# A small audio tower on one core: query|key and phase-encoder layers in pairs on the four 64x64 quarters of the array

## The diff under test

A new helper, `quads`, issues four matmuls with 64x64 weights and 64 partitions of input for a pair of tiles. The first tile of the pair (`flip` 0) uses the quarters on the diagonal of the array; the second (`flip` 1) reads the input of half 0 into output partitions 64 to 127 and the other way round, so its halves lie crossed in the bank. The weights are those of the same packed blocks, with only the two diagonal quarters read. Both tiles are claimed ahead of the four matmuls. The pairs are Wq|Wk, qw1|kw1 and qw2|kw2. The readers of the crossed `k` tile swap their halves; in the encoders the crossed first layer (`k1`) is crossed back by the second (`k2`). The PSUM plan and the orders on ScalarE and VectorE follow: queries come ahead of keys.

```diff
@@ -124,14 +124,12 @@
             fill(("cen3", c - 2), 16)
         if live(c - 3):
             fill(("var3", c - 3), 4)
-        if live(c - 6):
-            fill(("q1", c - 6), 6)
         if live(c - 5):
-            fill(("k1", c - 5), 6)
+            fill(("q1", c - 5), 6), fill(("k1", c - 5), 6)
         if c == 7:
             fill(("v3", 0), 5)
     for c in range(CHUNKS):
-        fill(("k2", c)), fill(("q2", c))
+        fill(("q2", c)), fill(("k2", c))
     for c in range(1, CHUNKS):
         fill(("v3", c), 5)
     for s in range(CHUNKS + 4):
@@ -337,6 +335,16 @@
                 mm(ps(t), center_r[:, :], hh[:, c, :], start=True, stop=False)
                 mm(ps(t), center_r[:, :], hlo[:, c, :], start=False, stop=True).then_inc(full(t), 1)
 
+            def quads(straight, crossed):
+
+                for t, _, _, _ in (straight, crossed):
+                    claim(pe, t)
+                for t, weight, x, flip in (straight, crossed):
+                    for h in range(HALVES):
+                        last = mm(ps(t, half[h ^ flip]), w(weight, h * D, D, half[h]), x[half[h], t[1], 0:CW],
+                                  start=True, stop=True)
+                    last.then_inc(full(t), 1)
+
             def variance(i, c):
                 pe.wait_ge(sq_ready[i], c + 1)
                 t = (f"var{i}", c)
@@ -401,9 +409,7 @@
                     c = s - 4
                     pe.wait_ge(w_loaded[1], 16)
                     evacuated(pe, ("cen1", c))
-                    for n, wn in (("q", "Wq"), ("k", "Wk")):
-                        claim(pe, (n, c))
-                        mm(ps((n, c)), w(wn), x1[:, c, 0:CW], start=True, stop=True).then_inc(full((n, c)), 1)
+                    quads((("q", c), "Wq", x1, 0), (("k", c), "Wk", x1, 1))
                 if live(s - 5):
                     c = s - 5
                     pe.wait_ge(constants, CONSTANTS)
@@ -526,20 +532,16 @@
                         centre(3, h2, c - 2)
                 if live(c - 3):
                     variance(3, c - 3)
-                for n, behind in (("q1", 6), ("k1", 5)):
-                    if live(c - behind):
-                        t = (n, c - behind)
-                        evacuated(pe, ("cen3", c - behind))
-                        claim(pe, t)
-                        mm(ps(t), w(n[0] + "w1"), x3[:, c - behind, 0:CW], start=True, stop=True).then_inc(full(t), 1)
+                if live(c - 5):
+                    evacuated(pe, ("cen3", c - 5))
+                    quads((("q1", c - 5), "qw1", x3, 0), (("k1", c - 5), "kw1", x3, 1))
                 if c == 7:
                     values(("v3", 0), x3, "vw")
 
             for c in each:
-                for n, first_layer, src in (("k2", "k1", k1), ("q2", "q1", q1)):
-                    evacuated(pe, (first_layer, c))
-                    claim(pe, (n, c))
-                    mm(ps((n, c)), w(n[0] + "w2"), src[:, c, 0:CW], start=True, stop=True).then_inc(full((n, c)), 1)
+                evacuated(pe, ("q1", c))
+                evacuated(pe, ("k1", c))
+                quads((("q2", c), "qw2", q1, 0), (("k2", c), "kw2", k1, 1))
             for c in range(1, CHUNKS):
                 values(("v3", c), x3, "vw")
 
@@ -678,8 +680,8 @@
 
                     act.wait_ge(constants, CONSTANTS)
                     arrived(act, ("k", c))
-                    f(diag[half[1], c, :, 1, :], ps(("k", c), half[1]).rearrange("p (b t) -> p b t", t=TOK),
-                      ACT.Identity, bias=w("bk", rows=half[1])).then_inc(free(("k", c)), 1)
+                    f(diag[half[1], c, :, 1, :], ps(("k", c), half[0]).rearrange("p (b t) -> p b t", t=TOK),
+                      ACT.Identity, bias=w("bk", rows=half[0])).then_inc(free(("k", c)), 1)
                 if live(s - 5):
 
                     c = s - 5
@@ -749,11 +751,11 @@
             act.preload_act_table(ACT.Tanh)
 
             for c in each:
-                for n, dst in (("k1", k1), ("q1", q1)):
+                for n, dst in (("q1", q1), ("k1", k1)):
                     arrived(act, (n, c))
                     f(dst[:, c, 0:CW], ps((n, c)), ACT.Tanh, bias=w(n[0] + "b1")).then_inc(free((n, c)), 1)
             for c in each:
-                for n, dst in (("k2", kf), ("q2", qf)):
+                for n, dst in (("q2", qf), ("k2", kf)):
                     arrived(act, (n, c))
                     f(dst[:, c, 0:CW], ps((n, c)), ACT.Tanh, bias=w(n[0] + "b2")).then_inc(free((n, c)), 1)
             act.preload_act_table(ACT.Sin)
@@ -914,8 +916,8 @@
                     dve.wait_ge(w_loaded[1], 16)
                     dve.wait_ge(constants, CONSTANTS)
                     arrived(dve, ("k", c))
-                    ts(diag[half[0], c, :, 0, :], ps(("k", c), half[0]).rearrange("p (b t) -> p b t", t=TOK),
-                       w("bk", rows=half[0]), None, ALU.add).then_inc(free(("k", c)), 1)
+                    ts(diag[half[0], c, :, 0, :], ps(("k", c), half[1]).rearrange("p (b t) -> p b t", t=TOK),
+                       w("bk", rows=half[1]), None, ALU.add).then_inc(free(("k", c)), 1)
                 if live(s - 5):
 
                     c = s - 5
@@ -1071,7 +1073,7 @@
             layer1_values(0)
 
             for c in each:
-                for n, folded, dst in (("k2", k_folded, kf), ("q2", q_folded, qf)):
+                for n, folded, dst in (("q2", q_folded, qf), ("k2", k_folded, kf)):
                     evacuated(dve, (n, c))
                     stt(out=dst[:, c, 0:CW], in0=dst[:, c, 0:CW], scalar=w("fold"), in1=dst[:, c, 0:CW],
                         op0=ALU.mult, op1=ALU.min).then_inc(folded, 1)
```

## The program it belongs to

```python
def attention(x):                       # x: [b, n, 64]
    q = x @ Wq + bq                     # 64 x 64 weights
    k = x @ Wk + bk
    v = x @ Wv + bv
    score = softmax(einsum('bnd,bmd->bnm', q, k) / 64)
    ...

def encode_phase(x, w1, b1, w2, b2):    # once for keys, once for queries
    h = tanh(einsum('bld,ed->ble', x, w1) + b1)            # 64 -> 64
    return tanh(einsum('bld,kd->blk', h, w2) + b2) * pi    # 64 -> 32

def phase_attention(x):
    key_phase, query_phase = encode_phase(x, kw1, ...), encode_phase(x, qw1, ...)
    value = einsum('bld,ed->ble', x, vw) + vb
    # cos and sin of both phases, causal sums over l of cos|sin(key) * value,
    # combined with cos|sin(query) and divided by sqrt(32 * position)
```

## Where the time went without the edit

| | |
|---|---|
| median of 3 executions | 168.3 us (167.91 to 169.99) |
| span of the profiled execution, first to last instruction | 166.1 us |
| busy TensorE (PE) | 149.6 us (90%) |
| busy weight loads (PEld) | 95.0 us (57%) |
| busy ScalarE (ACT) | 106.2 us (64%) |
| busy VectorE (DVE) | 91.7 us (55%) |
| busy GpSimd (POOL) | 35.9 us (22%) |
| mean granted TensorE clock | 0.998 of 2.4 GHz |
| share of the chain of waits | PE 64%, ACT 13%, DVE 11%, issue 4%, DMA 4% |

### Its profile

The page is one execution under the profiler, slowest core; times in us unless marked ns, Lnnn a source line. Parts: engine busy times, 40 slices in busy tenths (PEclk is TensorE's granted clock), DMA queues, the critical chain, the costliest instruction groups (busy, mean ns, idle before and its releaser), DMA issues.

```text
span 166.1 us, 2913 instructions
## 1 busy us (share of the span) xinstructions
PE 149.6 (90%) x1078; PEld 95.0 (57%) x1078; DVE 91.7 (55%) x229; ACT 106.2 (64%) x216; POOL 35.9 (22%) x46
## 2 busy tenths in 40 slices
PE   0899899979989598999999899599989999999993
PEld 0434467767445377577555567576557946556440
DVE  0013654999775989333223169583279655646451
ACT  3066987662468878275249999977989863536250
POOL 8900231356801584022020000000440000000000
PEclk9999999999999999999999999999999999999999
DMA  5992000000000586000000000000365000001011
GB/s 147 430 435 105 0 4 0 2 0 6 0 0 4 136 218 179 4 0 0 0 0 0 4 0 0 4 0 4 91 143 125 0 4 33 11 0 44 4 44 44
DMA packets 4669, 9.24 MB, mean 56 GB/s; under 512 B 688, under 2 KB 3888, under 8 KB 4528
## 3 DMA queue, kind: packets, MB, share of 16 engines
q1 hardware_dynamic: 4512, 8.68, 16.7%
q10 hardware_dynamic: 144, 0.38, 0.8%
HBM read 4.64 MB, written 0.74 MB: 32 GB/s over the span
## 4 chain that ended last, share of the span: by engine, by line
PE 64%; ACT 13%; DVE 11%; issue 4%; DMA 4%; SPq 2%; DVEq 0%
PE bank L611 7%; PE bank L518 6%; ACT lnv L644 4%; ACT rstd L648 4%; PE bank L588 4%; PE bank L344 3%; PE bank L589 3%; PE bank L389 3%; PE bank L372 3%; PE bank L628 3%; PE bank L542 3%; PE bank L578 3%; PE bank L484 3%; PE bank L618 3%; PE bank L329 2%
## 5 line engine op out<-in xcount | busy, mean ns | idle before, releaser
L895 DVE TENSOR_TENSOR x<-bank,rstd 128x360 f32<-128x360 f32 x16 | 8.5, 533 | 16.5 <-ACT rstd L648 16.5
L844 POOL TENSOR_TENSOR q<-x,e 128x360 fp32r<-128x360 f32 x8 | 7.6, 958 | 43.8 <-ACT e L653 43.8
L344 PE MATMUL bank<-sq,W 128*128 128x360 f32 x40 | 15.9, 484 | 0.0
L638 ACT ACTIVATE sq<-bank 128x360 f32<-128x360 f32 x16 | 7.5, 466 | 10.3 <-PE bank L338 8.2
L802 ACT ACTIVATE hid<-bank,W 128x360 f32<-128x360 f32 x18 | 9.4, 577 | 7.1 <-PE bank L589 6.8
L813 ACT ACTIVATE diag<-bank,W 128x360 f32<-128x360 f32 x16 | 9.0, 562 | 7.5 <-PE bank L611 4.4
L644 ACT ACTIVATE lnv<-bank,eps 128x360 f32<-128x360 f32 x20 | 11.2, 559 | 2.4 <-PE bank L344 1.6
L484 PE MATMUL bank<-xs,w1s 128*128 128x360 f32 x32 | 10.4, 346 | 1.7 <-DMA xs<-q 1.5
L1207 DVE TENSOR_TENSOR pT<-bank,diag 128x360 f32<-128x360 f32 x16 | 7.8, 528 | 7.3 <-PE bank L618 7.3
L611 PE MATMUL bank<-hid,W 128*64 128x360 f32 x64 | 11.4, 477 | 0.0
L588 PE MATMUL bank<-xs,e1s 128*128 128x360 f32 x32 | 11.1, 348 | 0.0
(11 more groups left out here) (181 smaller groups left out, 330.7 us busy)
## 6 DMA issues: line engine op xcount, KB each, us to landing
W<-wpack SPq DMA_DIRECT2D x1, 2474.0 KB, 11.4
xs<-e SPq DMA_DIRECT2D x8, 180.0 KB, 3.0
xs<-q SPq DMA_DIRECT2D x16, 90.0 KB, 2.4
X<-xblk SPq DMA_DIRECT2D x3, 368.0 KB, 5.8
xs<-e SPq DMA_DIRECT2D x8, 90.0 KB, 2.2
out<-X SPq DMA_DIRECT2D x4, 180.0 KB, 1.9
W<-wpack SPq DMA_DIRECT2D x1, 451.0 KB, 4.8
X<-xblk ACTq DMA_DIRECT2D x1, 368.0 KB, 3.9
```

Source lines behind the costliest of these rows:

```text
L344: mm(ps(t), w("mean"), sq[:, c, :], start=True, stop=True).then_inc(full(t), 1)
```

## Timing with the edit

Change in run time: +1.0%.

The changed kernel takes 169.59 us (median of 4, 169.10 to 170.54) beside 169.15 us for the kernel before (median of 4, 167.91 to 170.02). The ratio is 1.0102, 95% interval 1.0064 to 1.0141: about 1% slower, within the band of 2%. It compares fast executions alone, so it is not the quotient of the two medians. Over 35 later executions the kernel before has a median of 168.26 us.

A forecast was written before the change was run, and what follows sets the result against it. TensorE was taken to set the pace in the phase encoders, then ScalarE's own pace; the first attention was bound by ScalarE and VectorE. 168.3 less 1.8 us (2.0 less 0.2 for waits) gave 166.5 us, range 165.1 to 168.6.

The forecast's parts named there:

- A query|key pair on four quarters: Matmuls of the pairs: if the four quarters run together, a q|k pair takes about 0.65 us against 1.21 us.
- The tanh stage: Phase encoders, 16 tanh up to the sine table load: 9.18 us falls to ScalarE's own 7.2 us, 2.0 us less.
- The 0.2 us taken back for waits: Phase encoders: 0.2 us of the 2.0 us gain is lost to waits on both tiles of a pair.
- Nothing was counted ahead of the first tanh: Stretch before the encoders' first tanh: the prediction has no term for it, neither gain nor cost.
- In the first attention the change brings nothing: First attention: ScalarE and VectorE form the chain, TensorE finishes q and k early; gain nothing, at most 0.3 us.
- the 2.4 us taken off TensorE: First attention: TensorE work that the change removes, 2.4 us, expected to bring nothing, at most 0.3 us.
- what the tanh stage saves arrives at the end: From the encoders to the kernel's end: the 1.8 us saved comes off the total in full, 168.3 to 166.5 us.
- The rival that the prediction named: Pairs: only two quarters stream at a time, 1.2 us a pair as before; with added costs 169.9 us; no separate chance.
- its smaller part: Doubled matmul count and switches between array shapes add some 0.2 us to each of 8 encoder pairs, 1.6 us.
- the forecast 1.8: Phase encoders: expected net gain of 1.8 us, 2.0 us at ScalarE's pace less 0.2 us for waits.

## Review

### Why the prediction was wrong

The measured outcome, 1% slower instead of 1% faster, has one main cause: the faster pairs leave TensorE idle for 2.4 us among the first encoder layers and for 2.6 us ahead of the phase attention, and behind such gaps its granted clock falls from 2.4 to 1.2 GHz. In the profiled execution this costs 1.17 us behind the second gap, just what the pairs had saved (6.00 us instead of 4.83 from the first score matmul to the first centring). With both gaps filled by repeated matmuls and nothing else changed, the kernel took 167.94 us (0.998 of the kernel before, 0.9946 to 1.0013) with a mean clock of 1.0 in 12 of 12 executions, where the changed kernel took 169.59 us (1.0102, 1.0064 to 1.0141) with 0.978 to 0.990 in 4 of 4. By the Trainium skill, page "TensorE: Matmul & The Clock Gate", section "What's actually happening", the low clock is the default and activity releases it; the trace agrees, with 0.63 and 0.52 granted behind the gap and 1.0 with it filled.

- **A query|key pair on four quarters costs about 0.65 us instead of 1.21: right for pairs in a row.** There it costs 0.60 us. Between full matmuls it costs 0.96 us.
- **The tanh stage becomes bound by ScalarE's own pace, 2.0 us less, 1.8 after waits: right in its mechanism, too large.** It went from 9.18 to 8.01 us, 1.17 us less. ScalarE kept its 0.45 us a tanh but for one place, where it waited 0.55 us for the last first-layer pair and started that tanh 0.69 us late. TensorE had got to that pair late, since it stands behind another pair and the values of chunk 0, and those waited for banks that only the first tanh set free. The 0.2 us taken back for waits was this term, too small.
- **Nothing was counted ahead of the first tanh: wrong by 0.34 us.** A first-layer matmul stood ahead of the last variance before, and a pair stands there now. Both stream for 0.60 us, but TensorE loses 0.36 us around the pair: the starts into it, inside it, behind it and inside the matmul behind it are 0.40, 0.33, 0.39 and 0.41 us apart, where those of full matmuls are 0.30 apart. The last variance comes that much later, and with it the normalise chain and the tanh. This stretch took 5.38 or 5.39 us in all kernels with encoder pairs and 5.03 or 5.04 in the others. That the change between the two shapes costs it is read from these starts; no run took it away alone.
- **In the first attention the change brings nothing, at most a gain of 0.3 us: wrong in its sign.** The chain there does run through ScalarE and VectorE, and the 2.4 us taken off TensorE did not shorten it. But the change costs 0.50 us: VectorE now reads the keys (and their bias) from partitions 64 to 127 between operations that read from partition 0, and the key copy overlaps with neither neighbour, 0.24 us at each of the last two of the four copies. With query|key alone undone, the stage went back from 34.95 to 34.45 us; that the swapped read is what costs, and not the quarter matmuls, rests on the starts of the three operations in the timeline. By the Trainium skill, page "VectorE: DVE Perf Modes", section "Two Vector instructions with no wait between them", an instruction is held until all earlier ones have finished where one of its inputs starts in another group of 32 partitions than the first input of the last instruction that read the same memory; the trace agrees, with steps of 0.56 and 0.63 us instead of 0.45 and 0.50.
- **The failed step that turned the sign: that what the tanh stage saves arrives at the end.** Its 1.17 us did arrive at the first score matmul, and the price of TensorE's new idle time, matmuls at half clock that took 1.17 us longer in the profiled execution, was left out. The rival that the prediction named, two quarters at a time at 1.2 us a pair, did not happen; its smaller part, a price of the changes between array shapes, did, at one pair on the path. That the measured time lies near this rival's 169.9 us is chance.

The parts add up: +0.50 and +0.34, -1.17 for the pairs and +1.17 for one fall make +0.84 us on 168.26 us, 169.1 us. Against the forecast, 0.6 us of tanh saving, 0.34, 0.50 and 1.17 us are missing: 2.6 us on the 166.5. The changed kernel's four executions took 169.10, 169.36, 169.82 and 170.54 us, and three of them have a mean clock of 0.978 to 0.980, about twice as much lost as in the profiled one. A second fall behind the first gap would fit: with only the second gap filled, a fall was seen at 93 to 97 us, and cost 1.5 us of the tanh stage. But it is not shown for those executions, which have no profile, and with only the first gap filled 3 of 10 executions still had a mean clock of 0.98 (169.1 to 171.0 us). Where the second loss lies stays open. With query|key undone and both gaps filled the kernel took 167.47 us, 0.9957 of the kernel before (0.9923 to 0.9991): with the clock held the encoder pairs gain 0.8 us, less than half of the forecast 1.8.

### What to carry to other kernels

A faster matmul on a path that another engine then limits turns TensorE's work into gaps, and a gap has a price of its own at the clock; look where TensorE would fall idle, and ask what the matmuls behind them cost at half clock. Cheap repeats of a matmul that is there anyway show in one run whether the clock is the cause. When a layout is crossed to please one engine, look at the reader too: one copy that starts on other partitions than its neighbours cost 0.24 us here each time it was on the path. And keep matmuls of one shape together: a pair of quarters between full matmuls cost 0.96 us here, in a row 0.60.

### What the runs showed of the hardware

- Four float32 matmuls of 64x64 weights on the four quarters run together at full rate, 0.60 us for the four, as one full matmul takes: four records start every 0.30 us, and two quarters on one diagonal write the two halves of one bank at the same time.
- Behind idle stretches of 2.4 and 2.6 us of TensorE the granted clock fell, but not in each execution: with the later gap filled, 3 of 10 kept a mean clock of 1.0. The kernel before, with gaps of 0.6 and 0.9 us there, has a mean clock of 0.987 to 0.99 in 8 of 54 executions, all of them among its longest (169.23 to 170.02 us); where it falls in those is not known.
- A pair of 64x64 quarters between two full float32 matmuls costs 0.36 us more than a full matmul in its place, though the trace shows no wait there.
- The first 16 token records take 3.8 to 5.1 us with the same instructions, at 0.59 us a step at first and 0.30 later, so two profiles can differ by 1.2 us before the change acts at all.
